# A list scheduler with measured durations, a price for each switch to small tiles, and a preference for the running kind

## The edit

Only `plan()` changes, with its constants. The durations of nearly all kinds of job are replaced; each TensorE job that is of another kind (small tiles or not) than the one before it costs 0.1 us more; and in the choice among the jobs that can start, a TensorE job of the other kind has 2.0 taken off its rank. The instructions of each job stay as they are.

```diff
+MODE_SWITCH = 0.1
+STAY = 2.0
+
+def small_tiles(job):
+    return job[0] in ("PV", "nm", "vc") or job[0] == "ST" and job[2] == "B"
...
-SEM_HOP = 0.1
+SEM_HOP = 0.07
+PE_LATENCY = 0.15
...
     def mm(n, count=1, fp32=True):
-        return ("PE", count * (0.02 + n / (800 if fp32 else 2200)))
+        return ("PE", count * (0.005 + n / (592 if fp32 else 2390)))
     def act(n, count=1, columns=0):
-        return ("ACT", count * (0.06 + 0.095 * columns + n / 1215))
+        return ("ACT", count * (0.14 + 0.095 * columns + n / 1215))
     def dve(n, count=1):
-        return ("DVE", count * (0.065 + n / 960))
+        return ("DVE", count * (0.1 + n / 960))
...
-        add(("mid", *key), None, [dve_sb(n, 2), ("DVE", SEM_HOP), ("SP", 0.3)], [key], DMA_TIME)
-        add(("stk", *key), None, [("SP", 0.2)],
+        add(("mid", *key), None, [dve_sb(n, 2), ("DVE", SEM_HOP), ("SP", 1.5)], [key], 2.2)
+        add(("stk", *key), None, [("SP", 0.9)],
...
-             ("ones", *key)], DMA_TIME)
+             ("ones", *key)], 3.2)
...
-        add(("hid", hf), "AB", [mm(HT, 4), ("ACT", 1.3), act(HT, 4, 1), ("ACT", 1.3)], [("turn", 2, hf)])
+        add(("hid", hf), "AB", [mm(HT, 4), act(HT, 4, 1)], [("turn", 2, hf)])
...
-            add(("ST", c, kt), "AB", [mm(n + P / 2 * diagonal(c, kt), 4, False), act(columns)], [("nm", c), before,
+            add(("ST", c, kt), "AB", [mm(n + P * diagonal(c, kt), 1 if kt == "B" else 4, False), act(columns)], [("nm", c), before,
...
-            add(("PV", c, kt), "ACC" if i == 0 else None, [mm(n, 4, False)],
+            add(("PV", c, kt), "ACC" if i == 0 else None, [("PE", 0.01 + n / 592)],
...
-                               key=lambda o: rank[(o[2], o[3])] - 4 * (o[0] - first[0]))
+                               key=lambda o: rank[(o[2], o[3])] - 4 * (o[0] - first[0])
+                               - STAY * (o[1] == "PE" and small_tiles(o[2]) != tiled))
...
         clock[e] = start + stages[i][1]
+        if e == "PE":
+            clock[e] += MODE_SWITCH * (small_tiles(j) != tiled)
+            tiled = small_tiles(j)
...
-        now = clock[e] + SEM_HOP
+        now = clock[e] + SEM_HOP + (PE_LATENCY if e == "PE" else 0.0)
```

More of the change, by code:

```diff
@@ L196, in norm @@
     def norm(k, hf, src, affine):
-        add(("stats", k, hf), None, [dve(P, 2), dve(10, 2), ("DVE", SEM_HOP), ("POOL", 0.81 + SEM_HOP)], [src])
+        add(("stats", k, hf), None, [dve(P, 2), dve(10, 2), ("DVE", 0.3), ("POOL", 0.71 + SEM_HOP)], [src])
         add(("hat", k, hf), None, [dve_sb(P, 4 if affine else 2), ("DVE", SEM_HOP if affine else 0.0)], [("stats", k, hf)])
@@ L230, in plan @@
         n = norm(0, hf, ("load", f"x{hf}"), False)
-        add(("turn", 0, hf), "R" if hf else "ACC", [mm(P, 2.5, False), act(HT)], [n, ("col",)])
+        add(("turn", 0, hf), "R" if hf else "ACC", [mm(P, 1.05), act(HT)], [n, ("col",)])
         for what in "qk":
@@ L235, in plan @@
         add(("v", CAUSAL, hf), "R", [mm(P, 2), dve(HT)], [("turn", 0, hf), ("load", "bc0"), ("v_ones",)])
-    add(("ctxT",), "R", [mm(P, 2.5, False), act(S)], [("load", "ctx")])
+    add(("ctxT",), "R", [mm(P, 1.05), act(S)], [("load", "ctx")])
     split(("kc", 0), S, [("ctxT",), ("load", "w1"), ("col",)])
@@ L247, in plan @@
         add(("bias", "b2", hf), None, [pool(HT)], [("hat", 2, hf)])
-        add(("turn", 2, hf), "R", [mm(P, 2.5, False), act(HT)], [("hat", 2, hf)])
-        add(("hid", hf), "AB", [mm(HT, 4), ("ACT", 1.3), act(HT, 4, 1), ("ACT", 1.3)], [("turn", 2, hf)])
+        add(("turn", 2, hf), "R", [mm(P, 1.05), act(HT)], [("hat", 2, hf)])
+        add(("hid", hf), "AB", [mm(HT, 4), act(HT, 4, 1)], [("turn", 2, hf)])
         add(("ffn", 0, hf), "R", [mm(D, 8), dve(HT)], [("hid", hf), ("bias", "b2", hf)])
@@ L252, in plan @@
         norm(3, hf, ("ffn", 0, hf), False)
-        add(("turn", 3, hf), "R", [mm(P, 2.5, False), act(HT)], [("hat", 3, hf)])
+        add(("turn", 3, hf), "R", [mm(P, 1.05), act(HT)], [("hat", 3, hf)])
         split(("k", SELF, hf), HT, [("turn", 3, hf)])
@@ L258, in plan @@
         outs = [("out", GROUPS * (HALVES + hf) + g) for g in range(GROUPS)]
-        add(("turn", 11, hf), "R", [mm(P, 2.5, False), act(HT)], outs)
+        add(("turn", 11, hf), "R", [mm(P, 1.05), act(HT)], outs)
         add(("wo", SELF, hf), "R", [mm(D, 2), dve(HT)], [("turn", 11, hf), ("bias", "bo1", hf)])
@@ L262, in plan @@
         norm(4, hf, ("wo", SELF, hf), False)
-        add(("turn", 4, hf), "R", [mm(P, 2.5, False), act(HT)], [("hat", 4, hf)])
+        add(("turn", 4, hf), "R", [mm(P, 1.05), act(HT)], [("hat", 4, hf)])
         split(("q", CROSS, hf), HT, [("turn", 4, hf)])
         outs = [("out", GROUPS * (2 * HALVES + hf) + g) for g in range(GROUPS)]
-        add(("turn", 12, hf), "R", [mm(P, 2.5, False), act(HT)], outs)
+        add(("turn", 12, hf), "R", [mm(P, 1.05), act(HT)], outs)
         add(("wo", CROSS, hf), "R", [mm(D, 2), dve(HT)], [("turn", 12, hf), ("bias", "bo2", hf)])
@@ L270, in plan @@
         norm(5, hf, ("wo", CROSS, hf), False)
-        add(("turn", 5, hf), "R", [mm(P, 2.5, False), act(HT)], [("hat", 5, hf)])
+        add(("turn", 5, hf), "R", [mm(P, 1.05), act(HT)], [("hat", 5, hf)])
         add(("lin", hf), "AB", [mm(HT, 4), act(HT, 4, 1)], [("turn", 5, hf)])
@@ L274, in plan @@
         add(("ffn", 1, hf), "R", [mm(D, 8), dve(HT)], [("gate", hf), ("bias", "bff2", hf)])
-        add(("turn", 7, hf), "R", [mm(P, 2.5, False), act(HT)], [("ffn", 1, hf)])
+        add(("turn", 7, hf), "R", [mm(P, 1.05), act(HT)], [("ffn", 1, hf)])
         add(("kd", hf), "R", [mm(HT), act(HT)], [("turn", 7, hf)])
@@ L283, in plan @@
     add(("qd", "m"), "R", [mm(HT), act(HT)], both7)
-    add(("own",), "R", [mm(P, 2.5, False), dve(HT)], both7 + [("kd", 1), ("qd", "m")])
+    add(("own",), "R", [mm(P, 1.05), dve(HT)], both7 + [("kd", 1), ("qd", "m")])
     add(("bias", "m", 0), None, [pool(HT)], [("own",)])
@@ L303, in plan @@
             add(("bias", "c", 0), None, [pool(HT)], [("hat", k + 1, 0)])
-        add(("turn", turn, 0), "R", [mm(P, 2.5, False), act(HT)], [("hat", k + 1, 0)])
+        add(("turn", turn, 0), "R", [mm(P, 1.05), act(HT)], [("hat", k + 1, 0)])
         last = ("turn", turn, 0)
@@ L309, in plan @@
             norm(10, 0, ("h2",), True)
-            add(("turn", 10, 0), "R", [mm(P, 2.5, False), act(HT)], [("hat", 10, 0)])
+            add(("turn", 10, 0), "R", [mm(P, 1.05), act(HT)], [("hat", 10, 0)])
             last = ("turn", 10, 0)
@@ L333, in plan @@
                  "self": T if a == SELF else (u[1] + TPH + 1) * P}[u[2]]
-            add(key, "R", [mm(n * 1.05, 1, False), dve(n)], need)
+            add(key, "R", [mm(n + P * (a == CAUSAL and u[2] != "ctx"), 1, False), dve(n)], need)
             units.append(key)
-        add(("nm", c), "R", ([dve(8)] if joined(c) else []) + [("POOL", 0.57 + 2 * SEM_HOP), ("PE", 0.5), act(2 * HT, 2)], units)
+        add(("nm", c), "R", ([dve(8)] if joined(c) else []) + [("POOL", 0.67 + 2 * SEM_HOP), ("PE", 0.17), act(2 * HT, 2)], units)
         before = ("ST", c - 1, key_tiles(c - 1)[-1]) if c else None
@@ L350, in plan @@
         add(("acc", c), None, [act(HT)], [pv, ("out", c - 2) if c >= 2 else None])
-        add(("out", c), "R", [mm(P, 2.5, False), ("DVE", 0.25 + SEM_HOP)], [("acc", c)])
+        add(("out", c), "R", [mm(P, 1.05), ("DVE", 0.25 + SEM_HOP)], [("acc", c)])
     followers = {j: [] for j in jobs}
@@ L382, in plan @@
     ready = {(j, 0): 0.0 for j in jobs if not waiting[j]}
+    tiled = False
     while ready:
```

## What the kernel has to compute

```python
# block 0: causal self attention with the context's keys appended, then a feed-forward
k = concat([k_self, k_ctx]); v = concat([v_self, v_ctx])
scores = where(mask, einsum('bthd,bshd->bhts', q, k) * scale, -inf)
x = x + einsum('bhts,bshd->bthd', softmax(scores), v)
x = x + gelu(_ln(_ln(x)) @ w1 + b1) @ w2 + b2
# block 1: self attention, cross attention with the context, gated feed-forward
x = attention(ln32(x), ln32(x)) + x
x = attention(ln32(x), context) + x
x = geglu_ff(ln32(x)) + x
# blocks 2 and 3: attention with one head of 128 columns, layer norms, two gelu layers
```

## The kernel as it stood

| what | value |
|---|---|
| time, median of 3 runs | 310.67 us (310.2 to 311.63) |
| profiled execution, its own time | 310.09 us |
| its span, slowest core | 308.2 us (cores 305.4 to 308.2) |
| TensorE (PE) busy | 247.3 us, 80% |
| VectorE (DVE) busy | 174.9 us, 57% |
| ScalarE (ACT) busy | 168.8 us, 55% |
| GpSimd (POOL) busy | 51.7 us, 17% |

### Its profile

One profiled execution on the slowest core, in us unless ns is written; L12 is line 12 of the kernel. 1 busy time (PEld: TensorE's weight loads), 2 busy tenths in 40 slices (PEclk: granted clock), 3 DMA queues, 4 the chain that ended last, 5 costly groups with the idle time before them and its releaser, 6 DMA issues.

```text
span 308.2 us, 6143 instructions; the slowest of 8 cores (305.4 to 308.2 us)
## 1 busy us (share of the span) xinstructions
PE 247.3 (80%) x2178; PEld 140.1 (45%) x2178; DVE 174.9 (57%) x492; ACT 168.8 (55%) x289; POOL 51.7 (17%) x123
## 2 busy tenths in 40 slices
PE   0778998998997827777999999977889877859575
PEld 0556664454444524553543344533434565625232
DVE  6486675866772481658666667356273465262431
ACT  5635774466669616025867776846678553402232
POOL 8203413300030120101000002013011110020100
PEclk9999999999999875769999999997899999996879
DMA  6920052000001234000210000201200000000000
GB/s 165 311 100 2 2 155 54 2 2 2 0 3 33 31 102 103 2 0 0 79 29 0 2 2 0 86 18 40 66 2 2 1 2 0 0 0 2 0 0 17
DMA packets 14242, 10.91 MB, mean 35 GB/s; under 512 B 2381, under 2 KB 13831, under 8 KB 14087
## 3 DMA queue, kind: packets, MB, share of 16 engines
q1 hardware_dynamic: 13591, 9.99, 11.6%
q10 hardware_dynamic: 624, 0.54, 0.7%
HBM read 7.41 MB, written 3.12 MB: 34 GB/s over the span
## 4 chain that ended last, share of the span: by engine, by line
PE 48%; DVE 20%; ACT 13%; issue 11%; DMA 4%; POOL 2%; ACTq 1%; POOLq 0%; SPq 0%; DVEq 0%
PE psum L852 8%; DVE mx L1348 8%; PE psum L822 8%; PE psum L784 5%; PE psum L882 3%; PE psum L752 3%; ACT q_stack L1149 3%; DMA q_stack<-q_scratch 3%; ACT E L1161 2%; PE psum L848 2%; PE psum L776 2%; PE psum L996 2%; ACT acc_s L1169 2%; DVE st L1295 2%; DMA q_scratch<-parts 2%
## 5 line engine op out<-in xcount | busy, mean ns | idle before, releaser
L1348 DVE TENSOR_REDUCE mx<-psum 128x2 f32<-128x308 f32 (+5 forms) x176 | 93.4, 583 | 45.0 <-PE psum L780 12.0
L1161 ACT ACTIVATE E<-psum 128x1024 f32<-128x1024 f32 (+1 forms) x72 | 70.1, 976 | 38.4 <-PE psum L822 26.4
L822 PE MATMUL psum<-q_stack,k_stack 114*128 114x256 bf16 (+1 forms) x224 | 35.1, 266 | 3.4 <-ACT E L1161 1.9
L852 PE MATMUL psum<-E,v_self 128*9 128x256 f32 (+1 forms) x448 | 32.9, 366 | 0.6 <-ACT acc_s L1169 0.4
L784 PE MATMUL psum<-k_stack,q_stack 114*128 114x512 bf16 (+3 forms) x96 | 28.7, 326 | 5.4 <-DVE mx L1348 2.3
L1149 ACT COPY q_stack<-psum 2x512 bf16<-2x512 bf16 x48 | 27.5, 572 | 9.4 <-PE psum L801 8.4
L1599 POOL TENSOR_SCALAR nm<-mx 128x8 bf16<-128x8 f32 x24 | 5.8, 240 | 139.6 <-DVE mx L1348 87.5
L822 PEld LDWEIGHTS psum<-q_stack,k_stack 114*128 114x128 bf16 x224 | 19.8, 97 | 17.3 <-issue 7.0
L1587 POOL TENSOR_TENSOR rs<-ve,nhalf 128x2 f32<-128x2 f32 x17 | 12.2, 718 | 43.7 <-DVE ve L1302 43.7
L784 PEld LDWEIGHTS psum<-k_stack,q_stack 114*128 114x128 bf16 x96 | 9.0, 97 | 20.0 <-issue 14.2
L780 PE MATMUL psum<-k_stack,q_stack 114*128 114x256 bf16 x64 | 11.9, 297 | 4.6 <-DVE mx L1348 2.9
(11 more groups left out here) (183 smaller groups left out, 430.3 us busy)
## 6 DMA issues: line engine op xcount, KB each, us to landing
q_stack<-q_scratch SPq DMA_DIRECT2D x10, 192.0 KB, 3.4
wset<-in_weights SPq DMA_DIRECT2D x1, 1664.0 KB, 15.9
bc<-in_bc SPq DMA_DIRECT2D x1, 960.0 KB, 11.2
q_scratch<-parts SPq DMA_DIRECT2D x5, 192.0 KB, 2.3
wset<-in_weights SPq DMA_DIRECT2D x1, 832.0 KB, 9.2
k_stack<-k_scratch SPq DMA_DIRECT2D x4, 192.0 KB, 4.0
q_scratch<-parts SPq DMA_DIRECT2D x5, 128.0 KB, 2.0
k_scratch<-parts SPq DMA_DIRECT2D x2, 192.0 KB, 2.6
```

The lines of the kernel that those rows point to most:

```text
L822: mm = pe.matmul(ps[:, j * HT:j * HT + HT - q0], k, q, start=True, stop=not masked)
L852: mm = pe.matmul(o, v, e[:, j, 0:HT - q0], start=first, stop=last, tile_position=(0, KB * j), skip_group_check=True)
L1161: r = act.activation(e[:, :, 0:m], ps.rearrange("p (j t) -> p j t", j=4)[:, :, 0:m], ACT.Exp)
L1348: dve.tensor_reduce(o, src, AX.X, ALU.max).then_inc(frees(job), 1)
```

## Expected

TensorE was taken to set the pace around 60 to 90 us, 28.33 of 30 us busy. Fewer tile switches and truer prices gave 310.7 - 2.2 - 2 = 306.5 us, range 300 to 313.

## Measured

Run time went down by 1.4%.

| | before | after |
|---|---|---|
| time, median of 20 runs each | 310.87 us | 306.5 us (305.05 to 309.88) |
| ratio after to before | | 0.9855, 95% interval 0.9835 to 0.9874 |
| changes between small tiles and the whole array, counted in the order that `plan()` gives TensorE | 186 | 182 |
| `PV` jobs directly behind another `PV` | 3 of 88 | 4 of 88 |

In the profiled execution of the changed kernel cores 2 and 6 were granted a lower clock than most and ended last (305.0 us at 0.914, 307.9 us at 0.915), so what follows compares core 3 of before (305.4 us) with core 5 of after (300.5 us), which both had a mean clock of 0.942. In the changed kernel, L865 and L861 are the `PV` products, L835 and L831 the `ST` scores, L789 to L802 the `S` scores, L814 the turned maxima, L1403 the residual adds.

A forecast was written before the change was run, and what follows sets the result against it.

The forecast's parts named there:

- Its two terms: Over the whole kernel: 2.2 us from fewer TensorE tile switches and about 2 us from truer prices, both reaching the end.
- half of the 88 weighted-values steps: On TensorE: pairing all steps saves 9 us; half counted, 4.5 us, of which some 2.2 us reach the end.
- the cost of a switch: On TensorE around 60 to 90 us: a trip to small tiles and back costs about 0.2 us.
- the old price of a weighted-values step: In the planner: 4 x (0.02 + 256/800) = 1.36 us before, against 0.44 plus 0.1 for the switch now.
- truer durations: In gaps such as 90 to 120 us: score and projection work starts there, gaining another 2 us or so.
- Its way to slower: Small tiles on TensorE delay scores ScalarE and VectorE need; one late first-half chain costs 4 us net, 315 us; slower 0.24.

## Looking back

### Why the prediction was right

The main cause: the new order lets TensorE wait less in the causal attention. From 20 to 80 us its idle time falls from 5.97 to 2.05 us, the first feed-forward of the first half is done 4.4 us earlier (its residual add, the first of eight, starts at 98.1 instead of 102.5 us), and from there to the end the two kernels take 202.9 and 202.4 us, on cores of equal clock. When the causal attention alone was planned with the new numbers, the kernel took 307.3 us, with the same 2.07 us of idle time; the kernel with all of the change takes 306.5, the one before 310.9. The granted clock does not explain it: cores with a mean clock of 0.935 to 0.945 took 305.4 us in the kernel before (median of 76, in 27 executions) and 300.7 in the changed one (median of 47, in 20).

The prediction gave 306.5 us, and 306.5 was measured. Its two terms were both wrong, and their errors cancelled, so the exact agreement is luck.

- It held that half of the 88 weighted-values steps would come to stand in pairs, worth 4.5 us of TensorE and 2.2 us at the end. This step failed. The order has 182 changes of kind instead of 186, and one more weighted-values step directly behind another (4 instead of 3). Of the cost of a switch it was right: a weighted-values step takes 0.55 us behind work of the whole array and 0.43 behind small tiles. The Trainium skill, in "TensorEngine Tiling (Array Packing)", section Key Properties, says that changing the tiling mode drains TensorE. The trace agrees in so far as it shows about 0.1 us at each change; it does not show what the time goes to. Why so few pairs came was not tested. Probably two such steps are hardly ever ready together: each waits for its exponential of 0.98 us, and the preference only chooses among jobs that can start within 0.15 us of the earliest. When switch price and preference were put alone on the old durations, 20 changes of kind did go away and 11 steps stood behind another, and the kernel took 317.7 us.
- It put the old price of a weighted-values step at 1.36 us. That was misread: the call passes `False` for float32, so the old price was 4 x (0.02 + 256/2200) = 0.545 us, and the new one with a switch is 0.54. This price hardly changed.
- It gave truer durations 2 us, without a row, and looked for them in the gap from 90 to 120 us. The term was mis-sized and misplaced. The lead at the first residual is 4.4 us and comes from 20 to 80 us; the durations alone, without price and preference, make 3.9 of it. In the gap from 90 to 120 us TensorE was busy 19.68 us before and 19.94 after (cores 3 and 5), and from 80 to 140 us its idle time rose, from 16.5 to 18.7 us. A stretch of 90% busy looked full, but its idle tenth was mostly short waits in a fixed order, and those are what a scheduler can move. TensorE's own durations alone, put on the kernel before, removed 2.2 of the 3.9 us and gave 307.6 us, though part of that gain came after the first residual.
- Its way to slower was that small tiles hold back scores which ScalarE and VectorE wait for. No run shows it. The kernel with switch price and preference alone has 7.05 us of TensorE idle time in the causal attention and its first residual 2.3 us late, but ScalarE's waits for scores there add up to 17.9 us against 17.7 before, and VectorE's to 13.2 against 13.3. Most of its loss, 5.1 us, comes between the seventh residual and the last.

That the sign came out so is less sure than the mechanism. The durations alone won nearly the same lead (first residual at 98.6 us) and lost it later: 314.9 us. Without the preference it was 315.4. With the assumed hop at 0.072 instead of 0.070 us TensorE's first 385 jobs are the same, and the kernel took 310.0. There the second half's last projection came behind the first half's feed-forward output, at 242.5 instead of 238.4 us. So the lead of the causal attention follows from the durations, and whether it is kept is settled by near ties among the jobs of the two halves.

The place is known. These three kernels, and those with switch price and preference alone (317.7 us) and with TensorE's old durations (318.7), put the first half's gated feed-forward output on TensorE ahead of the second half's first feed-forward product; between the seventh residual and the last they take 9.8 to 16.7 us. The kernel before, the changed one, the one with TensorE's new durations alone and the two in which only the causal attention, or all but it, was planned with the new numbers have it the other way round and take 6.5. No run changed this place alone, so how much of each loss it makes is not settled; a lower clock goes with part of the loss (0.907 to 0.920 on the cores of the kernel with the durations alone, 0.914 to 0.947 in the changed one). The kernel with all but the causal attention planned anew (319.4 us) had its first residual only at 109.4 us; what made it so late stays open.

### What to carry to other kernels

A list scheduler with measured durations pays where a fixed in-order queue waits often and briefly: look for the idle tenth of a stretch that seems full, and mark each stage's end to see whether a lead is kept. Before crediting a price or a preference, count in the planned order what it is meant to reduce. And change one constant by a hair: if the time moves by most of the gain, what was found is one order and not a rule, and it is that order which should be kept. Then look for a place that most slow orders share: here it was one output of the first half standing ahead of the second half's next products.

### What the runs showed of the hardware

Cores that run the same order differ by more than the change. In the changed kernel's profiled execution core 0 took 300.0 us at a mean granted clock of 0.947 and core 2 took 305.0 at 0.914. The mean alone does not give the time: core 6 took 307.9 us at 0.915, core 3 took 301.9 at 0.920. All cores ran at the full 2.4 GHz from 20 to 80 us. In 80 to 160 us, with TensorE busy 61 of 80 us on core 5, that core had 0.91 and core 2 had 0.83, a mean between 2.4 and 1.2 GHz. Since the time is that of the slowest core, best cores at 300 us go with a median of 306.5.
